# Triangle attention on one core: the engines' loop over two pairs a turn, x of a pair in two buffers

## The chip, the core and the metric

The kernel runs on one core of a Trainium2 chip. The core has five engines with a queue of instructions each: PE (TensorE, the matmuls; its weight loads are listed as PEld), DVE (VectorE), ACT (ScalarE), POOL (GpSimd) and SP (SyncE, which here issues the DMAs). They run side by side and wait for each other by semaphores. The metric is the device time of one execution in microseconds (us). [...]

## What is computed

x has 192 rows of 192 pixels with 64 channels. It is group normalised, and along each row runs an attention with 4 heads of 32 channels, with a bias that depends on the pixel pair, a gate and an output projection; x itself is added at the end. Cut to what matters:

```python
x = pairwise_repr                                   # the normalised x
bias = einsum('bijd,dh->bhij', x, w_b)
q, k, v = (einsum('brnd,dhe->brhne', x, w.reshape(d, h, dh)) for w in (w_q, w_k, w_v))
scores = einsum('brhie,brhje->brhij', q, k) * scale + bias[:, None]
attn = softmax(where(mask, scores, -1e9), axis=-1)
o = einsum('brhij,brhje->brhie', attn, v).transpose(0, 1, 3, 2, 4).reshape(b, n, n, h * dh)
return x_in + o * sigmoid(x @ w_g + b_g) @ w_o
```

## The kernel before

Two rows of x make a pair; there are 96 pairs. In a first stage of some 75 us x is loaded, transposed into x_all, which keeps all of it in SBUF, and normalised there, and the bias and a flag are worked out. The flag chooses between two versions of the main stage, one with and one without a guard on the softmax; `by_bound` reads it on each engine. With these inputs the version without a guard runs. The Else version stands behind it in the code.

The main stage is a pipeline over pairs, written as a function `step(p, turn4)` for each engine. `steps` (L271) calls it for the first steps one by one, then in a loop (`Fori`, L275) with DEEP = 4 steps a turn, then for the last ones one by one. With FIRST = -3, STEADY = 8 and LAST = 92 there are 11 steps in front, 21 turns and 6 steps behind. Each engine has its own loop with its own branch. PE issues 240 matmuls and 240 weight loads in a step.

In step p the engines do:

- PE: `project_qk(p + 2)` (L858), `gate(p + 1)` (L872), `project_v(p + 1)` (L882, counted in v_mm), `attend(p)` (L906), `score(p + 2)` (L844), `project_out(p - 2)` (L925).
- ACT: copies out of PSUM (o_sb, qk, v_keys) and exponentials (prob, e_gate).
- DVE: denominators (L674), scores plus bias (L652), `residual(p - 2)` (L687, which adds x_nat and writes o_out, counted in out_ok), reciprocals (L681).
- POOL: half of the probabilities times the exponential of the bias (L381), and the gating product (L375).
- SP (`moves`, L315): waits for out_ok, stores pair p - 2 (L320), loads x_nat of pair p from HBM (L324), waits for v_mm, which tells that PE has read pair p, and copies pair p + 4 from x_all to x_dup (`duplicate`, L307, two DMAs at L312).

x_dup holds a pair twice, once in each half of the partitions, as PE needs it. It has DEEP = 4 buffers, with a semaphore dup_in each. `project_qk` waits for the one of its pair (L849). Four pairs are copied ahead of the loop.

Of the kernel before, what the change touches and what calls it, by code (L numbers as in the profile page):

```python
# [18 lines left out]

def triangle_attention(nc, x, mask, w_q, w_k, w_v, w_g, b_g, w_b, w_o, out):  # L20
    _, N, _, C = x.shape
    H = w_b.shape[1]
    E = w_q.shape[1] // H
    HE = H * E
    NP = N // 2
# [2 lines left out]
    KC = 64  # L28
    CHUNKS = N // KC
    PAIR = K3 * C  # L30
    DEEP = 4
    GROUPS = 32
    CG = C // GROUPS
    GN_EPS = 1e-5
# [14 lines left out]
    CONSTS = 8  # L49
    assert TURNS == TB * XBLK and DUOS % DEEP == 0  # L50
    assert HE == P and 2 * C == P and KC * 2 == P and CHUNKS == 3 and H == 4 and NP % 2 == 0 and CG == 2

    ctx = ExitStack()
    with ctx:
        def sb(name, shape, dt=F32):
            return ctx.enter_context(nc.sbuf_tensor(name, shape, dt))

        def sem(name):
            return ctx.enter_context(nc.semaphore(name))
# [47 lines left out]
        waited = sb("waited", [P, WAITED])  # L107
        x_dup = sb("x_dup", [P, DEEP, 2, N])
        x_nat = sb("x_nat", [P, 2, PAIR])
# [76 lines left out]
        def x_rows(n, pairs):  # L186
            return x[0, 2 * n:2 * (n + pairs), :, :].rearrange("a b c -> (a b) c").rearrange(
                "(n p k) c -> p n (k c)", p=P, k=K3)

        x_pairs = x[0].rearrange("a b c -> (a b) c").rearrange("(n p k) c -> n p (k c)", p=P, k=K3)  # L190
# [26 lines left out]
        p_norm = sem("p_norm")  # L217
# [10 lines left out]

        dup_in = [sem(f"dup_in{four}") for four in range(DEEP)]
        nat_in = [sem(f"nat_in{par}") for par in range(2)]  # L230
        qk_mm = sem("qk_mm")
        qk_ok = sem("qk_ok")
        v_mm = sem("v_mm")
# [13 lines left out]
        out_ok = sem("out_ok")  # L247
# [7 lines left out]
        def after(eng, s, count):  # L255

            if not isinstance(count, int) or count > 0:
                eng.wait_ge(s, count)

        def runs(q):  # L260

            return not isinstance(q, int) or 0 <= q < NP
# [3 lines left out]
            first = 4 * DEPTH * (g // DEPTH) + g % DEPTH + 2 * DEPTH * half  # L266
            return x_all[:, :].rearrange("p (d w) -> p d w", w=2 * PAIR)[:, first:first + DEPTH + 1:DEPTH, :]

        FIRST, STEADY, LAST = -3, 8, NP - 4

        def steps(eng, step):  # L271

            for p in range(FIRST, STEADY):
                step(p, p % DEEP)
            with eng.Fori(0, (LAST - STEADY) // DEEP) as k:  # L275
                for d in range(DEEP):
                    step(DEEP * k + (STEADY + d), (STEADY + d) % DEEP)
            for p in range(LAST, NP + 2):
                step(p, p % DEEP)

        def by_bound(eng, run):

            eng.wait_ge(flag_ok, 1)
            safe = eng.value_load(flag[0:1, 0:1], min_val=0, max_val=1)
            with eng.If(safe == 1):
                run(False)
            with eng.Else():
                run(True)
# [3 lines left out]
        @block.sync  # L292
        def _(sp):
            loads = [(wq_sb[:, :], w_q), (wk_sb[:, :], w_k), (w_qk[C:P, :], w_k), (wv_in[0:C, :], w_v), (wv_in[C:P, :], w_v),
                     (wg_in[0:C, :], w_g), (wg_in[C:P, :], w_g), (wo_sb[:, :], w_o),
                     (bg_sb[:, :], b_g.rearrange("(p a) -> p a", a=1))]
            keys = mask.rearrange("a (p b) -> p (a b)", b=1)
            loads += [(wb_in[0:C, 0, :], w_b), (wb_in[C:P, 1, :], w_b)]
            loads += [(mask_u8[KC * r:KC * (r + 1), c:c + 1], keys[KC * c:KC * (c + 1), :]) for c in range(CHUNKS) for r in range(2)]
            for b in range(XBLK):  # L300
                if b >= 2:
                    for dst, src in loads[2 * (b - 2):2 * (b - 1)]:
                        sp.dma_start(dst, src).then_inc(w_in, 16)  # L303
                sp.dma_start(x_all[:, b * NBLK * PAIR:(b + 1) * NBLK * PAIR].rearrange("p (n w) -> p n w", n=NBLK),
                             x_rows(b * NBLK, NBLK)).then_inc(x_in[b], 16)

            def duplicate(q, four):  # L307

                odd = four % 2
                pair = x_all[C * odd:C * (odd + 1), bass.ds((q - odd) * PAIR, 2 * N)]  # L310
                for half in range(2):
                    sp.dma_start(x_dup[C * half:C * (half + 1), four, :, :].rearrange("p r n -> p (r n)"),  # L312
                                 pair).then_inc(dup_in[four], 16)

            def moves(guard):  # L315
                def step(p, turn4):
                    par = turn4 % 2
                    if runs(p - 2):
                        sp.wait_ge(out_ok, p - 1)
                        sp.dma_start(out_rows[bass.ds(p - 2, 1), :, :].rearrange("a p w -> p (a w)"),  # L320
                                     o_out[:, par, :]).then_inc(stored[par], 16)
                    if runs(p):

                        sp.dma_start(x_nat[:, par, :], x_pairs[bass.ds(p, 1), :, :].rearrange("a p w -> p (a w)")).then_inc(nat_in[par], 16)  # L324
                    if runs(p) and runs(p + DEEP):
                        sp.wait_ge(v_mm, p + 1)
                        duplicate(p + DEEP, turn4)
                steps(sp, step)

            for q in range(DEEP):  # L330
                sp.wait_ge(p_norm, 1 if q < 2 else 3)
                duplicate(q, q)
            by_bound(sp, moves)
            for par in range(2):
                sp.wait_ge(stored[par], 16 * NP // 2)
# [397 lines left out]
        def _(pe):  # L733
# [94 lines left out]
            def products(guard):  # L828
                def apart(q):

                    if not isinstance(q, int):
                        pe.nop(nofuse=True)
# [13 lines left out]
                        last.then_inc(s_mm[c - 1] if c > 0 else s_first, 1)  # L846

                def project_qk(q, four):
                    pe.wait_ge(dup_in[four], 8 * (q - four) + 32)  # L849
                    after(pe, s_ok[0], q)  # L850
                    if not guard:
                        after(pe, e_ok[0], q)
                    apart(q)
                    for a in range(2):
                        rows = slice(C * a, C * (a + 1))
                        for h in range(H):
                            cols = slice(h * E, (h + 1) * E)
                            last = pe.matmul(qk_ps[cols, a, :], w_qk[rows, cols], x_dup[rows, four, :, :].rearrange("p r n -> p (r n)"),  # L858
                                             start=True, stop=True, tile_position=(C * a, h * E))
                    last.then_inc(qk_mm, 1)  # L860
# [68 lines left out]
                def step(p, turn4):  # L929

                    par = turn4 % 2
                    if runs(p + 2):
                        project_qk(p + 2, (turn4 + 2) % DEEP)
                    if runs(p + 1):
                        gate(p + 1, (turn4 + 1) % DEEP)
                        project_v(p + 1, (turn4 + 1) % DEEP)
                    if runs(p):
                        attend(p, par)
                    if runs(p + 2):
                        score(p + 2)  # L940
                    if runs(p - 2):
                        project_out(p - 2, par)
# [27 lines left out]
```

## Time and profile before

| | |
|---|---|
| median of 3 runs | 875.0 us (869.38 to 882.47) |
| the profiled execution | 879.05 us |
| its span, first to last instruction | 877.2 us |
| busy: PE, PEld, DVE, ACT, POOL | 675.8, 471.4, 515.7, 499.7, 393.7 us |
| mean granted clock of PE | 0.924 |

An engine's busy time is a union of its instructions' times; matmuls overlap in the pipeline, so a busy PE is not a PE at its peak. Waits and branches run on an engine's sequencer and are not counted as busy. DMA packets are listed by queue; those of the kind "instruction" fetch the engines' own code.

### The profile page before, as it was taken

The numbers are of one execution on the slowest core, as the hardware profiler recorded it, in microseconds if no ns is written. First come the engines' busy times: TensorE is split into PE (matmuls) and PEld (weight loads), VectorE is DVE, ScalarE is ACT, GpSimd is POOL, SyncE is SP. The second block draws the span as 40 slices with busy tenths as digits, with TensorE's granted clock in tenths as the row PEclk, the third lists the DMA queues.
The fourth block names the chain that finished last, engine by engine and source line by source line (L and its number), as shares of the span: only waits on it lengthen the run. The fifth ranks groups of instructions, "written<-read, shape, count | busy, mean of one in ns | idle before, by whom it ended". The sixth has DMA issues, their size and how long they took to land.

```text
span 877.2 us, 53219 instructions
## 1 busy us (share of the span) xinstructions
PE 675.8 (77%) x23384; PEld 471.4 (54%) x23384; DVE 515.7 (59%) x802; ACT 499.7 (57%) x926; POOL 393.7 (45%) x347
## 2 busy tenths in 40 slices
PE   5786887687777877877777877876876877877884
PEld 4533665465555555555545655544654554655553
DVE  5784666645655654664655655655655556456565
ACT  4585765555655654665555655654655655556562
POOL 5522555434444443543544544534445445345452
PEclk9878999988989999989999989999989999889898
DMA  9510122211221211211212212212112112112211
GB/s 282 162 37 19 31 59 54 54 49 40 58 54 45 58 50 49 58 51 48 58 40 58 58 41 59 57 41 58 51 48 59 40 50 59 48 40 58 58 50 42
DMA packets 57204, 51.10 MB, mean 58 GB/s; under 512 B 7376, under 2 KB 56976, under 8 KB 56976
## 3 DMA queue, kind: packets, MB, share of 16 engines
q1 hardware_dynamic: 56976, 47.48, 20.3%
q8 instruction: 214, 3.51, 1.8%
q14 instruction: 14, 0.11, 0.0%
HBM read 19.14 MB, written 9.44 MB: 33 GB/s over the span
## 4 chain that ended last, share of the span: by engine, by line
PE 63%; issue 19%; DMA 6%; SPq 5%; DVE 4%; POOL 1%; ACT 1%; DVEq 0%; POOLq 0%
PE ps L906 26%; PE ps L844 11%; PE ps L858 10%; DMA x_dup<-x_all 5%; PE ps L882 4%; PE ps L925 4%; PE ps L872 4%; SPq L303 2%; SPq L324 2%; POOL prob L381 1%; DVE prob L652 1%; PE ps L789 1%; SPq L312 1%; PE ps L741 1%; DMA mask_u<-in_L_conv_mask 1%
## 5 line engine op out<-in xcount | busy, mean ns | idle before, releaser
L381 POOL TENSOR_TENSOR prob<-prob,ebias 128x384 f32<-128x384 f32 x192 | 267.1, 1412 | 342.3 <-ACT prob L481 342.3
L681 DVE RECIPROCAL rec<-den 128x192 f32<-128x192 f32 x192 | 245.3, 1319 | 0.0
L674 DVE SCALAR_TENSOR_TENSOR den<-e_gate,ps 128x192 f32<-128x192 f32 x192 | 62.4, 354 | 303.1 <-PE ps L906 302.9
L858 PE MATMUL ps<-x_dup,w_qk 64*32 64x384 f32 x1536 | 114.4, 566 | 108.9 <-issue 93.7
L906 PE MATMUL ps<-prob,ones_e 64*32 64x192 f32 x4608 | 152.7, 333 | 38.7 <-issue 38.6
L457 ACT ACTIVATE qk<-ps 128x768 f32<-128x768 f32 x96 | 77.9, 811 | 153.8 <-PE ps L858 152.1
L652 DVE TENSOR_TENSOR prob<-ps,bias 128x384 f32<-128x384 f32 x192 | 136.8, 753 | 26.4 <-PE ps L844 22.1
L906 PEld LDWEIGHTS ps<-prob,ones_e 64*32 64x32 f32 x4608 | 104.2, 110 | 68.9 <-issue 62.1
L906 PE MATMUL ps<-prob,v_keys 64*32 64x192 f32 x4608 | 130.9, 353 | 12.7 <-issue 4.0
L375 POOL TENSOR_TENSOR o_gated<-o_sb,rec 128x384 f32<-128x384 f32 x96 | 96.3, 1004 | 95.6 <-DVE rec L681 95.6
L844 PE MATMUL ps<-qk 32*64 32x192 f32 x4608 | 127.4, 340 | 5.0 <-issue 4.0
L487 ACT ACTIVATE prob<-prob 128x384 f32<-128x384 f32 x192 | 130.3, 679 | 0.0
L481 ACT ACTIVATE prob<-ps 128x384 f32<-128x384 f32 x192 | 115.1, 650 | 13.3 <-PE ps L844 8.0
L462 ACT ACTIVATE o_sb<-ps 128x192 f32<-128x192 f32 x96 | 31.8, 331 | 143.2 <-PE ps L906 143.2
L906 PEld LDWEIGHTS ps<-prob,v_keys 64*32 64x32 f32 x4608 | 88.8, 113 | 32.0 <-issue 27.6
L844 PEld LDWEIGHTS ps<-qk 32*64 32x64 f32 x4608 | 77.8, 131 | 51.0 <-issue 34.4
L858 PEld LDWEIGHTS ps<-x_dup,w_qk 64*32 64x32 f32 x1536 | 22.4, 111 | 133.7 <-issue 130.0
L882 PE MATMUL ps<-wv_in,x_dup 64*32 64x64 f32 (+1 forms) x3072 | 74.1, 268 | 0.9 <-issue 0.9
L882 PEld LDWEIGHTS ps<-wv_in,x_dup 64*32 64x32 f32 x3072 | 70.4, 117 | 6.7 <-issue 1.9
L872 PE MATMUL ps<-x_dup,wg_in 64*32 64x192 f32 x1536 | 70.9, 363 | 0.8 <-ACT prob L481 0.4
L925 PE MATMUL ps<-wo_sb,o_gated 128*32 128x64 f32 (+1 forms) x3072 | 63.1, 220 | 8.9 <-POOL o_gated L375 4.1
L925 PEld LDWEIGHTS ps<-wo_sb,o_gated 128*32 128x32 f32 x3072 | 47.9, 130 | 36.6 <-ACT o_sb L464 23.4
(103 smaller groups left out, 424.3 us busy)
## 6 DMA issues: line engine op xcount, KB each, us to landing
x_dup<-x_all SPq DMA_DIRECT2D x192, 96.0 KB, 2.8
x_all<-in_x SPq DMA_DIRECT2D x12, 768.0 KB, 6.9
x_nat<-in_x SPq DMA_DIRECT2D x96, 96.0 KB, 2.9
out<-o_out SPq DMA_DIRECT2D x96, 96.0 KB, 2.1
mask_u<-in_L_conv_mask SPq DMA_DIRECT2D x6, 0.1 KB, 5.4
wv_in<-in_L_conv_w_v SPq DMA_DIRECT2D x2, 32.0 KB, 6.0
wg_in<-in_L_conv_w_g SPq DMA_DIRECT2D x2, 32.0 KB, 6.1
wq_sb<-in_L_conv_w_q SPq DMA_DIRECT2D x1, 32.0 KB, 6.4
```

The lines of the kernel that those rows point to most:

```text
L375: pool.tensor_tensor(o_gated[:, par, :].rearrange("p (r n) -> p r n", r=2), o_sb[:, par, :, :], rec[:, par, :, :], ALU.mult).then_inc(og_o ...
L381: pool.tensor_tensor(tile, tile, six(ebias[:, :, :, :], part), ALU.mult).then_inc(p_high, 1)
L481: act.activation(six_in_banks(probs_of(par, HIGH), part), scored(HIGH, part), ACT.Exp).then_inc(e_ok[part], 1)
L487: act.activation(tile, tile, ACT.Exp).then_inc(p_low, 1)
L652: dve.tensor_tensor(six_in_banks(probs_of(par, LOW), part), scored(LOW, part), six_in_banks(bias[:, 0:H // 2, :, :], part), ALU.add).then_ ...
L681: dve.reciprocal(rec[:, par, r, :], den[:, r, :]).then_inc(rec_ok, 1)
L844: last = pe.matmul(block_ps(h, c)[half, :], qk[rows, 1, r, KC * c:KC * (c + 1)], qk[rows, 0, r, :], start=True, stop=True, tile_position=( ...
L858: last = pe.matmul(qk_ps[cols, a, :], w_qk[rows, cols], x_dup[rows, four, :, :].rearrange("p r n -> p (r n)"), start=True, stop=True, tile ...
L872: pe.matmul(gate_ps[cols, r, :], wg_in[rows, cols], x_dup[rows, four, r, :], start=True, stop=True, tile_position=(C * r, h * E))
L882: last = pe.matmul(v_ps[E * quarter:E * (quarter + 1), a, at:at + width], x_dup[rows, four, r, keys:keys + E], wv_in[rows, first:first + w ...
L906: last = pe.matmul((o_ps if values else sum_ps)[r][cols, :], values_of(par, c, h)[keys, :] if values else ones_e[keys, :], prob[keys, par, ...
L925: last = pe.matmul(out_ps[rows, half, at:at + cols.stop - cols.start], pixels[:, k, rows], wo_sb[:, cols], start=True, stop=True, tile_pos ...
```

## The change

The loop takes two pairs a turn (DEEP = 2), and x_dup has two buffers. Four steps fewer stand in front of the loop (STEADY = 4), so it now makes 44 turns over steps 4 to 91. With two buffers a pair's copy can start only when the pair two before it has been read. In SP's step the copy now comes first, for pair p + 3, behind a wait for v_mm of pair p + 1; then x_nat of pair p is loaded, with a wait for out_ok of its own; then pair p - 2 is stored. Two pairs are copied ahead in place of four. PE's count for dup_in rises by 16 a pair in place of 8, as each of the two semaphores now counts every second pair.

```diff
-    DEEP = 4
+    DEEP = 2
-        FIRST, STEADY, LAST = -3, 8, NP - 4
+        FIRST, STEADY, LAST = -3, 4, NP - 4
                 def step(p, turn4):
                     par = turn4 % 2
+                    if runs(p + 1) and runs(p + 3):
+                        sp.wait_ge(v_mm, p + 2)
+                        duplicate(p + 3, 1 - par)
+                    if runs(p):
+
+                        after(sp, out_ok, p - 1)
+                        sp.dma_start(x_nat[:, par, :], x_pairs[bass.ds(p, 1), :, :].rearrange("a p w -> p (a w)")).then_inc(nat_in[par], 16)
                     if runs(p - 2):
                         sp.wait_ge(out_ok, p - 1)
                         sp.dma_start(out_rows[bass.ds(p - 2, 1), :, :].rearrange("a p w -> p (a w)"),
                                      o_out[:, par, :]).then_inc(stored[par], 16)
-                    if runs(p):
-
-                        sp.dma_start(x_nat[:, par, :], x_pairs[bass.ds(p, 1), :, :].rearrange("a p w -> p (a w)")).then_inc(nat_in[par], 16)
-                    if runs(p) and runs(p + DEEP):
-                        sp.wait_ge(v_mm, p + 1)
-                        duplicate(p + DEEP, turn4)
             for q in range(DEEP):
-                sp.wait_ge(p_norm, 1 if q < 2 else 3)
+                sp.wait_ge(p_norm, 1)
                 duplicate(q, q)
                 def project_qk(q, four):
-                    pe.wait_ge(dup_in[four], 8 * (q - four) + 32)
+                    pe.wait_ge(dup_in[four], 16 * (q - four) + 32)
```

## Rows read from the trace of the kernel before

**Rows 1.** The page: the chain that ended last, shares of the span by engine.

```profile
PE 63%; issue 19%; DMA 6%; SPq 5%; DVE 4%; POOL 1%; ACT 1%; DVEq 0%; POOLq 0%
```

**Rows 2.** Source view of L275, the loop's branch: ns min/median/max, first and last start.

```profile
L275 PEldq COMPARE_BRANCH  x21: 83/3687/3892, 171.3 to 842.0; - x21
L275 DVEq COMPARE_BRANCH  x21: 50/56/67, 172.1 to 842.8; - x21
...
L275 ACTq COMPARE_BRANCH  x21: 40/45/54, 178.7 to 844.7; - x21
```

**Rows 3.** DMA view of 171.3 to 842: queue, kind, packets, MB, share.

```profile
q1 hardware_dynamic: 35840, 31.48, 18.0%
q8 instruction: 180, 2.95, 2.0%
```

**Rows 4.** The chain from 206 to 241 us: start us, us, what.

```profile
206.38 3.43 issue
...
212.69 3.43 PE ps L906 x96
...
217.90 0.81 PE ps L858 x16
...
219.03 0.38 PE ps L882 x29
...
219.53 1.46 PE ps L906 x51
220.99 0.62 issue
221.60 1.20 PE ps L906 x45
222.81 1.22 PE ps L844 x48
224.03 0.56 PE ps L925 x32
224.58 1.06 issue
...
240.55 3.46 issue
```

**Rows 5.** Windows: us, busy PE, PEld, DVE, ACT, POOL (count), PE clock, DMA, GB/s.

```profile
206.40:215.30 8.90, 5.42 (x135) 3.78 (x142) 3.30 (x4) 3.25 (x6) 3.47 (x3) 0.62 0.19 50
206.38:224.58 18.20, 13.97 (x480) 9.76 (x480) 9.63 (x15) 9.50 (x19) 7.56 (x7) 0.81 0.18 48
224.58:240.55 15.97, 12.78 (x481) 8.91 (x480) 9.57 (x15) 9.51 (x19) 7.58 (x7) 1.00 0.21 53
140.80:842.00 701.20, 550.05 (x20162) 386.76 (x20164) 402.96 (x587) 397.61 (x756) 316.85 (x252) 0.93 0.20 52
```

**Rows 6.** Waits of SP from 137 to 842: us in total, times, longest.

```profile
SPq L312 <- PE ps L882: 0.4, 1, 0.4
```

**Rows 7.** Timeline around 225 us: start, us, engine, line, operation.

```profile
225.09 0.35 DVE L687 TENSOR_TENSOR o_out<-ps,x_nat 128x192 f32<-128x192 f32 x1
...
226.72 1.74 SPq L312 DMA_DIRECT2D x_dup<-x_all  x2
```

**Rows 8.** The chain one turn later, from o_out to the next projection.

```profile
252.57 0.36 DVE o_out L687
...
253.67 1.09 SPq L324
...
255.54 3.33 DMA x_dup<-x_all
...
259.15 0.88 PE ps L858 x16
```

**Rows 9.** Source view of L312, the copies, from 137 to 842.

```profile
DMA to landing us min/median/max: 2.1/2.9/4.1
```

**Rows 10.** Timeline of PE in front of the loop: the projection of two steps.

```profile
110.89 0.88 PE L858 MATMUL ps<-x_dup,w_qk 64*32 64x384 f32 x16
...
141.21 0.88 PE L858 MATMUL ps<-x_dup,w_qk 64*32 64x384 f32 x16
```

## The prediction

> **What bounds the kernel now.** I read the chain of work first [rows 1]. PE carries 63% of it and "issue", time in which PE waits for nothing that the profile shows, 19%: some 167 us of 877. Nothing else carries more than 6%. So the question is what that issue time is.
>
> The loop's own instructions answer it [rows 2]. The backward branch (L275) takes a median of 56 ns on DVE, 45 on ACT, the like on POOL and SP, and 3687 ns on PE. The traffic on the instruction queues says why [rows 3]: from the first backward branch of PE to its last, 20 turns, queue q8 fetches 180 packets of 16 KB, nine a turn, and q14 has no row at all, though all five engines go round. The four small loops stay where they are; PE fetches its loop again in every turn.
>
> The chain of one turn, 206.38 to 240.55, shows what that costs [rows 4]. It opens with 3.43 us of issue at the branch and has shorter holes, of which two stand here, at 220.99 and 224.58, and three more follow in the turn at the same distance. Between two holes lie about 125 matmuls, 45 + 48 + 32 in the rows, each with its weight load. So a packet is about 250 instructions, and PE halts where it steps from one to the next: the next one is asked for too late. A turn issues 961 matmuls and 960 loads [rows 5] and some waits, between 7.5 and 8 packets; with one fetched ahead beyond the end that is the nine.
>
> [...] The first attention of the turn takes 3.43 us, the second 1.46 + 1.20 us without its hole [rows 4].
>
> The loop from 140.80 to 842.00 is 701.2 us for 84 steps, 8.35 each. In it DVE is busy 386.8 us, ACT 403.0, POOL 316.9 [rows 5]: 4.6, 4.8 and 3.8 us a step, none of them the bound.
>
> **The change, part by part.**
>
> *Two pairs a turn.* The loop's code halves, to about 990 instructions, four packets, five if it starts inside one, and one fetched ahead: six at most. Turns go from 21 to 44. All now hangs on whether PE still holds the first packet when it jumps back. The trace bounds this from both sides only. Nine packets in rotation are not held, and loops of the other engines, far shorter, are. Six lies between. So there are two prices.
>
> If the loop stays: no branch stall, no cold stretch, no holes. A step is then what the second step of the turn takes without its hole [rows 4]: from 217.90 to 224.58, less 0.62, 6.06 us. That is the lower bound of a step.
>
> If it is fetched again, each turn is the first half of a turn of today: branch stall, cold stretch, two pairs. From 206.38 to 224.58 that is 18.20 us, against 15.97 us for the second half [rows 5]: 9.10 us a step.
>
> *Two buffers for x_dup, fetched three pairs ahead.* Today the copies of pair p+4 are issued in SP's step p behind the store of p-2 and x_nat of p. After the change they stand in step p+1, first in it, behind x_nat of p and the store of p-2 of the step before. On the queue that is the same place. New is that the wait there is a real one: PE must have read the old pair (v_mm, which is counted after L882) one step later than today. Behind this wait on SP stand x_nat and the store, which nobody needs for a step or more. Today SP's wait for L882 costs 0.4 us in the whole loop [rows 6]. L882 ends 1.51 us after a step begins (219.03 + 0.38, from 217.90 on) [rows 4], and o_out ends 0.86 us into one: with a step due at 224.58, o_out runs 225.09 to 225.44, and the copies go out at 226.72, 2.14 us in [rows 7]. So v_mm is there first, with 0.6 us to spare: I cost it at nothing. If SP got rid of its store and x_nat sooner, 0.6 us is all that it could take.
>
> What is late next is this very chain. In the turn after, it shows whole [rows 8]: o_out from 252.57, then the store, x_nat (1.09 us of issue) and the copies, of which the last takes 3.33 us from 255.54, and the next projection at 259.15. That is 6.22 us from o_out's end (252.93); with the 0.86 us ahead of it a step can't be shorter than 7.1 us when it runs as slowly as here. The median copy lands 2.9 us after its issue, not 3.33 [rows 9]; with that, and a second copy that starts 0.6 us after the first one's 226.72 [rows 7], as an issue takes about that, it lands at about 230.2, 5.6 us after 224.58, and with the 0.28 us from landing to matmul of rows 8 a step is 5.9. Steps will therefore lie between PE's own 6.06 and the slow chain's 7.1. I take the middle, 6.6 us: with PE at 6.06 most steps have no slack left for a slow issue.
>
> *Fewer pairs in front.* Steps 4 to 7 move into the loop. They took 110.89 to 141.21, 30.3 us [rows 10]. The first pass through the loop is fetched like straight code: two steps at those 7.6 us in place of 6.6, +2 us. At the start only pairs 0 and 1 are copied ahead; pairs 2 and 3 are copied when the pair that has their buffer is read, while the pipeline fills. Each such copy needs about 3.8 us with its issue (0.6 and 2.9 us [rows 9], and the semaphore), and what PE does meanwhile covers some of it: between nothing and two times 3.8, and I take one, 4 us. The wait ahead of x_nat moves no instruction: today it stands behind the same count of out_ok. The semaphore's new count costs nothing.
>
> **The sum.** The 88 steps that the new loop covers take 30.3 + 701.2 = 731.5 us today. With the loop held: 88 x 6.6 + 2 + 4 = 587, 144.5 us less. The profiled execution took 879.05 us (877.2 us of span and 1.85 around it), 4 above the median of 875.0. So 734.5 on its own time and 730 on the median. Between the bounds of a step, 6.06 and 7.1, it is 683 to 774.
>
> **The rivals.**
>
> *PE fetches its loop again, at twice as many branches (slower).* For it: the trace holds no PE loop that came back without a fetch, and PE never asks for more than one packet ahead, as a memory of two packets would. Against it: nine packets in rotation miss in any memory that holds eight or fewer and replaces the oldest, so today's misses don't show a small one. It decides at six packets. Price: 88 x 9.10 + 4 = 805 in place of 731.5, +73: 948 us.
> [...]
>
> *The loop stays, but the copy chain runs at its slow end.* With PE faster every step needs its copies in time, where today the turn of rows 8 shows them in the chain and that of rows 4 does not. At 7.1 us a step, as in rows 8, to 7.4 with 0.3 us more (the slowest landing, 4.1 us, is 0.8 above the 3.33 there, and not every step draws it) it is 774 to 801 us. Against it: the copies don't grow, and the median landing is shorter [rows 9].
>
> *The branch finds its target, but each new packet is still fetched.* Then the pace is that of the unrolled steps, (141.21 - 110.89) / 4 = 7.6 us [rows 10]: 88 x 7.6 + 4 = 673, 58.5 less: 816 us.
>
> **How the numbers follow.** By the rows alone a memory of two to eight packets fits what is seen; six to eight hold the loop. I lean to it, since a loop of eight packets and one ahead misses by a single one, and the four other engines show that an engine can come back without a fetch. 0.59 for the forecast, 0.06 for the slow copy chain, 0.04 for fetching without the stall, 0.31 for fetching all again. The likeliest case's own range is 690 to 775. It holds only about 6 in 10, so the range reaches to the rival: 690 to 955. Faster by over 2% 0.68, within 2% 0.02, slower by over 2% 0.30; 2% is about what a measurement of this kernel can tell from no change.
>
> **What would show it.** Held: PE's branch (L275) under 0.1 us in the source view, next to no packets on q8 between PE's first and last branch in place of 180, a granted clock of 1.00 in the loop, steps of 6 to 7 us, and x_dup's DMA as PE's longest wait. Fetched again: 44 branches of 3.4 to 3.9 us, about 11 or 12 packets for four pairs, a lower mean clock. If the time falls but steps stay above 7 us, SP's waits say whether v_mm or o_out holds the copies. The forecast is wrong if PE's memory holds fewer than six packets.

## The result and the profile after

The changed kernel takes 664.98 us (median of 4 runs, 664.84 to 665.76) against 874.32 us before (median of 4): a ratio of 0.7622, 95% interval 0.7589 to 0.7655. The ratio is one of means, without a run of the kernel before, 882.47 us, that counts as slow. The profiled execution took 665.76 us, 213.3 less than the one before. So the loop of two pairs stays in PE's memory, as forecast, and the time lies 25 us below the range: the gain was forecast at 144.5.

The chain that ended last, shares of the span by engine, answers to [rows 1]:

```profile
PE 82%; issue 7%; DVE 4%; SPq 3%; DMA 2%; ACT 1%; POOL 0%; POOLq 0%; DVEq 0%
```

Issue has gone from 19% of 877 us to 7% of 664, 167 to 46 us. The source view of L275, ns min/median/max, answers to [rows 2]:

```profile
L275 PEldq COMPARE_BRANCH  x44: 83/215/246, 126.3 to 630.5; - x44
L275 DVEq COMPARE_BRANCH  x44: 50/56/67, 127.1 to 631.3; - x44
```

PE now branches 44 times and needs 0.215 us for it, not 3.69. The DMA view of the loop, 127.5 to 630 us, answers to [rows 3]; the row of q8, PE's instruction queue, is missing, where 180 packets stood (from the first branch, at 126.3, it is one packet):

```profile
q1 hardware_dynamic: 38528, 33.84, 25.2%
q14 instruction: 2, 0.02, 0.0%
```

One turn in the chain (start us, us, what), to be read beside [rows 4]:

```profile
250.10 0.81 PE ps L859 x16
250.90 0.33 PE ps L873 x16
251.23 0.38 PE ps L883 x29
251.61 0.11 issue
251.72 2.19 PE ps L907 x96
253.91 1.22 PE ps L845 x48
255.13 0.56 PE ps L926 x32
255.69 0.30 issue
255.99 0.88 PE ps L859 x16
256.87 0.33 PE ps L873 x16
257.19 0.37 PE ps L883 x26
257.56 0.32 issue
257.88 2.19 PE ps L907 x96
260.06 1.22 PE ps L845 x48
261.29 0.56 PE ps L926 x32
261.84 0.81 PE ps L859 x16
```

From 250.10 to 261.84 two steps take 11.74 us, 5.87 each, and nothing but PE and short holes stands in the chain. No hole, a time in which PE starts nothing, is over 0.32 us; the one of 0.30 follows the branch. The windows view of the whole loop answers to the last of [rows 5]: the granted clock is 1.00, and DVE and ACT are at 81 and 80% of the time. That clock is a share of full speed, and the traces show two levels of it: 0.50, as from 210 to 212 us before, and 1.00, as from 230 to 232 (windows view).

```profile
110.50:630.50 520.00, 486.10 (x21139) 372.30 (x21140) 420.75 (x617) 415.10 (x794) 334.07 (x264) 1.00 0.25 67
```

The 88 steps take 520.0 us where the same steps took 731.5: 211.5 of the 213.3 us. The rest is in the last steps, 33.4 us for 35.2. An estimate of where it came from: four steps took 33.54 us from branch to branch [rows 2] and take 23.45 now, in two turns, 10.1 less. The branch is 3.3 of that (3.69 less twice 0.215), and the first step after it 2.2 (8.09 from 209.81 to 217.90 [rows 4], less 5.86; the granted clock is 0.62 on the mean up to 215.30 [rows 5], the cold stretch of the prediction). The remaining 4.6 are left for the holes at the packets' ends and what they delay.

On SP's queue the step after 250.10 (timeline) and the landing of the copies (source view of L312) answer to [rows 7] and [rows 9]:

```profile
251.14 0.35 SPq L324 DMA_DIRECT2D x_nat<-in_x  x1
251.68 0.35 SPq L327 DMA_DIRECT2D out<-o_out  x1
252.26 1.13 SPq L312 DMA_DIRECT2D x_dup<-x_all  x2
```

```profile
DMA to landing us min/median/max: 2.0/2.1/4.0
```

The copies go out 2.16 us into this step (2.14 before; 2.27 on the mean of the loop), but land in a median of 2.1 us, not 2.9.

### The profile page after: what moved, and what is told of

The parts are those of the page before. It is cut to its first block, busy times and chain, and to the rows that moved or that the text cites. A ratio compares the mean times of both kernels' runs of the same rounds, so it can differ in the third digit from the quotient of the medians.

```text
span 663.9 us, 53822 instructions
## 1 busy us (share of the span) xinstructions
PE 585.1 (88%) x23384; PEld 438.1 (66%) x23384; DVE 512.5 (77%) x802; ACT 496.9 (75%) x926; POOL 394.8 (59%) x347
## 4 chain that ended last, share of the span: by engine, by line
PE 82%; issue 7%; DVE 4%; SPq 3%; DMA 2%; ACT 1%; POOL 0%; POOLq 0%; DVEq 0%
PE ps L907 31%; PE ps L845 18%; PE ps L859 13%; PE ps L926 8%; PE ps L883 6%; PE ps L873 5%; SPq L303 2%; DVE x_all L596 2%; DMA x_dup<-x_all 1%; DMA mask_u<-in_L_conv_mask 1%; SPq L304 1%; PE ps L742 1%; PE ps L790 0%; DVE bias_rows L608 0%; DVE rec L682 0%
## 5 line engine op out<-in xcount | busy, mean ns | idle before, releaser
L907 PE MATMUL ps<-prob,v_keys 64*32 64x192 f32 x4608 | 117.5, 327 | 21.2 <-issue 15.6
L907 PE MATMUL ps<-prob,ones_e 64*32 64x192 f32 x4608 | 117.4, 323 | 0.6 <-issue 0.6
L907 PEld LDWEIGHTS ps<-prob,v_keys 64*32 64x32 f32 x4608 | 83.8, 106 | 34.3 <-issue 33.9
L859 PE MATMUL ps<-x_dup,w_qk 64*32 64x384 f32 x1536 | 86.2, 504 | 20.0 <-issue 17.5
L907 PEld LDWEIGHTS ps<-prob,ones_e 64*32 64x32 f32 x4608 | 96.2, 105 | 0.9 <-issue 0.9
L926 PE MATMUL ps<-wo_sb,o_gated 128*32 128x64 f32 (+1 forms) x3072 | 60.7, 220 | 6.2 <-POOL o_gated L376 4.1
L475 ACT ACTIVATE e_gate<-ps,neg_bg 128x384 f32<-128x384 f32 x96 | 55.8, 582 | 4.7 <-PE ps L883 2.7
L883 PE MATMUL ps<-wv_in,x_dup 64*32 64x64 f32 (+1 forms) x3072 | 58.4, 248 | 0.7 <-issue 0.7
L883 PEld LDWEIGHTS ps<-wv_in,x_dup 64*32 64x32 f32 x3072 | 57.8, 106 | 1.6 <-issue 1.0
L873 PE MATMUL ps<-x_dup,wg_in 64*32 64x192 f32 x1536 | 53.4, 327 | 0.0
```

The costliest lines, as they stand in the source:

```text
L873: pe.matmul(gate_ps[cols, r, :], wg_in[rows, cols], x_dup[rows, four, r, :], start=True, stop=True, tile_position=(C * r, h * E))
L883: last = pe.matmul(v_ps[E * quarter:E * (quarter + 1), a, at:at + width], x_dup[rows, four, r, keys:keys + E], wv_in[rows, first:first + w ...
L907: last = pe.matmul((o_ps if values else sum_ps)[r][cols, :], values_of(par, c, h)[keys, :] if values else ones_e[keys, :], prob[keys, par, ...
L926: last = pe.matmul(out_ps[rows, half, at:at + cols.stop - cols.start], pixels[:, k, rows], wo_sb[:, cols], start=True, stop=True, tile_pos ...
```

## Experiments

Two questions were left: whether it is the loop's length that counts, and where its limit lies; and why a step takes 5.86 us and not 6.6.

**Four pairs a turn again, all else as changed.**

```diff
-            with eng.Fori(0, (LAST - STEADY) // DEEP) as k:
-                for d in range(DEEP):
-                    step(DEEP * k + (STEADY + d), (STEADY + d) % DEEP)
+            with eng.Fori(0, (LAST - STEADY) // 4) as k:
+                for d in range(4):
+                    step(4 * k + (STEADY + d), (STEADY + d) % DEEP)
```

> The changed kernel with the loop alone undone: four pairs a turn again (22 turns), still two buffers for x_dup and the new order on SP. Theory A (PE's loop of some 990 instructions is held and comes back without a fetch; one of 1,975 is not): the branch on PE takes 3.4 to 3.9 us again, about nine packets a turn are fetched on q8, a step takes about 8.35 us and the time is 665 + 88 x 2.5 = 885 us, between 860 and 895. Theory B (the earlier copies and the order on SP made the gain, the loop's length is a side matter): 665 to 700 us, whatever the branch does.

It took 915.38 us. PE's branch and the packets of q8 between the first and the last branch:

```profile
L275 PEldq COMPARE_BRANCH  x22: 83/3421/3805, 140.4 to 877.9; - x22
```

```profile
q8 instruction: 189, 3.10, 1.8%
```

Nine packets in each of 21 turns, 3.4 us a branch: theory A holds, and all of the gain comes with the loop's length. But the time is 20 us over theory A's 895, and 53 over the kernel before as timed on the same chip (862.75). The next run asks why.

**The kernel before, its loop moved.** Only STEADY = 8 becomes 4, so that the four-pair loop begins where it did in the run above, with four buffers and the old order.

```diff
-        FIRST, STEADY, LAST = -3, 8, NP - 4
+        FIRST, STEADY, LAST = -3, 4, NP - 4
```

> The kernel before with STEADY = 4 alone: four pairs a turn, four buffers and the old order on SP, but the loop begins at the same place of PE's code as in the run with four pairs and two buffers, which took 915 us. Theory P (it is the place of the loop in the packets that cost those 40 us: 125 instructions are left in its first packet in place of 222, so nine packets hold its code in place of eight and there is one hole more): 905 to 925 us here too. Theory Q (the two buffers and the new order cost them): 870 to 885 us here, as before the change.

915.36 us, 1.047 of before (1.041 to 1.053). The chain of one turn, beside [rows 4]:

```profile
426.25 3.41 issue
429.66 1.42 PE ps L858 x16
431.07 0.64 PE ps L872 x16
431.71 0.59 PE ps L882 x22
432.30 0.89 issue
```

A hole stands right behind the branch, after 54 matmuls with their loads (and some waits). There the loop's first packet ends: it holds 122 of the loop's instructions, where the kernel before has 222 (counted in the trace from the loop's first instruction to the hole; the holes after it follow every 256). The expectations have 125 for the 122, which changes none of the counts of packets. So the 1,975 instructions of the loop lie in nine packets and not eight. PE stands at one packet's end more, for 0.89 us in the rows above. Nine packets are fetched a turn all the same: before the change they are the loop's eight and one ahead, here they are the loop's own nine. The ninth holds only 61 of its instructions, and no tenth is fetched (189 packets in the 21 turns). As the two runs were on different chips, both were timed again on one:

> The kernel of loop4 once more, timed on the same chip as the next: on different chips they stood at 1.061 (one time) and 1.047 of the kernel before. If the two buffers and the new order on SP cost something while the loop is fetched, this one is 1 to 2% above the next, 925 us against 915; if the place of the loop is all, the two agree within 0.5%.

> The kernel before with STEADY = 4, timed on the same chip as the one ahead of it. As before_s4: 1.047 of the kernel before, 1.041 to 1.053.

1.0446 (1.037 to 1.052) and 1.0462 (1.040 to 1.053), 914.11 and 914.88 us: what costs here is that the loop begins four steps earlier. The two buffers and the new order on SP cost nothing that can be measured, and gain nothing, while the loop is fetched. By the traces of the kernel before and of its moved loop, 34.93 us a turn against 33.54, the new place makes up some 31 us for 88 steps; the four steps that moved from in front into the loop cost some 3 more (7.6 us each there [rows 10], 8.4 in the loop).

**How long the loop may be.** A first try put empty instructions at the end of PE's step:

> The changed kernel with 256 empty instructions (nop) on PE at the end of each step of the loop: the turn of two pairs grows from about 990 to 1,502 instructions, 5.9 packets, so six or seven with its ends, seven or eight with the one fetched ahead. What it tells is read from the branch and the packets, as the nops cost time of their own (an estimate of 3 to 10 us a step, from sequencer instructions of 21 to 50 ns in the trace that can partly run ahead). Theory A with a memory of eight packets: branch on PE as after the change, about 0.2 us, no packets on q8 during the loop. With a memory of six packets or fewer: 3.4 us and more a branch and seven or eight packets in each of 44 turns.

> The same with 384 nops a step: a turn of some 1,758 instructions, 6.9 packets, seven or eight with its ends, eight or nine with the one fetched ahead. With a memory of eight packets it stands at the edge: held (branch 0.2 us, no packets) if its ends lie well, else fetched in every turn (3.4 us and more, eight or nine packets). With a larger memory it is held in any case, with a smaller one it is fetched in any case. Where it is fetched, the copies show whether fetching slows them: theory F says x_dup lands in a median of 2.8 us as before the change, theory O (the order on SP made the copies faster) says 2.1 us as after it.

They took 667.60 and 665.54 us with the same 53,822 instructions in the trace as the changed kernel: the nops never became instructions, and the runs tell only that the result repeats. So small matmuls took their place, behind the waits of project_qk:

```diff
                     apart(q)
+                    if not isinstance(q, int):
+                        for _ in range(64):          # 80, 96
+                            pe.matmul(bank[0:E, QK_BANK, UW + 64:UW + 65], ident[0:C, 0:E], ident[0:C, 0:1],
+                                      start=True, stop=True, tile_position=(0, 0), skip_group_check=True)
```

> The changed kernel with 64 small matmuls more in each step of PE's loop (one column each, into a free corner of the projection's bank, read by nobody; each becomes two matmuls and two weight loads): the turn grows from 990 to 1,502 instructions, six or seven packets with its ends and one fetched ahead. They cost time of their own, an estimate of 2 to 5 us a step from the 10 to 20 ns by which the trace's short weight loads follow each other. A memory of eight packets: PE's branch stays at about 0.2 us and no packets pass on q8 during the loop; 850 to 1,100 us. A memory of six or fewer: a branch of 3.2 us and more in each of 44 turns and seven or eight packets a turn; over 1,050 us.

> The changed kernel with 80 small matmuls more a step: 1,630 instructions a turn. With 125 in its first packet the loop spans seven packets, (1,630 - 125) / 256 = 5.9 more, and one is fetched ahead: eight in all, as with 64 a step (1,502); with 96 (1,758) it spans eight and needs nine. A memory of exactly eight packets: held, a branch of about 0.2 us and no packets on q8 in the loop; about 1,330 us (44 x 2 x 6.1 x 80/64 us for the small matmuls, on 665). If instructions are what is counted and not whole packets, with a limit between 1,502 and 1,630: fetched, 3.2 us and more a branch.

> The same with 96 small matmuls a step: 1,758 instructions a turn, seven or eight packets with its ends, eight or nine with the one ahead. A memory of eight packets: held only if the loop spans seven, that is if it begins in the first 34 instructions of one; otherwise a branch of 3.2 us and more in every turn and eight or nine packets a turn. A larger memory: held.

Each of them became two matmuls and two weight loads: the source view of their line (L857) has 11,264 of both in the run with 64, which is 2 x 64 x 88, and the pages count 34,648 of both for 23,384 in the changed kernel. PE's branch in the three, with 64, 80 and 96 of them, each from its own source view, and the packets of q8 in the last:

```profile
L275 PEldq COMPARE_BRANCH  x44: 76/208/238, 137.1 to 1164.5; - x44
```

```profile
L275 PEldq COMPARE_BRANCH  x44: 76/208/245, 137.3 to 1311.3; - x44
```

```profile
L275 PEldq COMPARE_BRANCH  x44: 83/4817/5122, 140.7 to 1772.7; - x44
```

```profile
q8 instruction: 387, 6.34, 1.8%
```

With 1,502 and 1,630 instructions a turn the loop is held, with 1,758 it is not (387 packets in 43 turns, nine a turn). The first packet holds 122 of them, so the three loops lie in 1 + 1,380 / 256, 1 + 1,508 / 256 and 1 + 1,636 / 256 packets, rounded up seven, seven and eight. With the one fetched ahead: eight, eight, nine. In the run with 80 that one is in the trace: it is fetched at 135.72 us, before the first branch at 137.3, and no packet of q8 follows until the loop ends. So the traces fit a memory of eight packets of 256 instructions, of which the one ahead takes one: seven would have had to fetch with 80, and nine would have held the loop with 96. The times were 1199.71, 1346.66 and 1811.91 us; the first lies over its 850 to 1,100, since a small matmul cost more than I took it for: 6.1 us a step for 64, where the 10 to 20 ns of the estimate were a spacing of weight loads (48 of L906 in 0.86 us before, one of them 0.107, make 16 ns).

**The order on SP.** The store goes back ahead of x_nat:

```diff
-                    if runs(p):
-                        after(sp, out_ok, p - 1)
-                        sp.dma_start(x_nat[:, par, :], ...).then_inc(nat_in[par], 16)
                     if runs(p - 2):
                         sp.wait_ge(out_ok, p - 1)
                         sp.dma_start(out_rows[bass.ds(p - 2, 1), :, :]..., o_out[:, par, :]).then_inc(stored[par], 16)
+                    if runs(p):
+                        after(sp, out_ok, p - 1)
+                        sp.dma_start(x_nat[:, par, :], ...).then_inc(nat_in[par], 16)
```

> The changed kernel with the store of pair p-2 ahead of the load of x_nat again, as before the change; the loop stays. Theory F (instruction packets held up the copies before): x_dup lands in 2.1 us, the step stays 5.86 us, time 665 us within 0.5%. Theory O (the order of store and x_nat made the copies land 0.7 us sooner): landing 2.8 us, and with a slack of 0.67 to 1.05 us for the copies now, a step up to 0.1 us longer, 665 to 675 us.

664.35 us, ratio 0.7714 (0.765 to 0.778) on a chip where the kernel before took 862.75. The landing stays:

```profile
DMA to landing us min/median/max: 2.0/2.1/3.3
```

Theory O falls. For theory F the traces can be sorted: a copy either has an instruction packet of q8 in flight between its issue and its landing or not (start and duration of the packets against issue and landing of the copies). In the loop before, 151 copies had one and landed in a median of 2.96 us, 17 had none and took 2.17. In the run with 96 small matmuls, which has the new order and two buffers, it is 148 with 2.82 and 24 with 2.09 from the first branch to the last; with 80, where the loop is held, the median is 2.1. After the change none has one: 2.12. So the copies were slow in the traces of before because PE's code was being fetched at the same time. How the one holds up the other is not shown.

**How much room the copies have.** Each copy is cut into four DMAs in place of two, with PE's count doubled to fit:

```diff
                 for half in range(2):
-                    sp.dma_start(x_dup[C * half:C * (half + 1), four, :, :].rearrange("p r n -> p (r n)"),
-                                 pair).then_inc(dup_in[four], 16)
+                    for r in range(2):
+                        sp.dma_start(x_dup[C * half:C * (half + 1), four, r, :], pair[:, N * r:N * (r + 1)]).then_inc(dup_in[four], 16)
-                    pe.wait_ge(dup_in[four], 16 * (q - four) + 32)
+                    pe.wait_ge(dup_in[four], 32 * (q - four) + 64)
```

> The changed kernel with each copy of a pair cut into four DMAs in place of two: the same bytes, two more issues of about 0.55 us each on SP, so the last copy lands 1.1 us later. The trace shows 0.67 us from landing to the projection in one step and 1.05 us in the other, of which about 0.25 us is needed, and a step of 5.86 us. If that slack is real, the copies now set the step: about 2.3 us into the step plus three issues and a landing (1.65 + 2.1) plus 0.25 = 6.3 us, 0.45 x 88 = 40 us more, 705 us (between 680 and 720). If the copies had more room than the trace shows: 665 us.

684.89 us, 0.7848 of before (0.781 to 0.789): 20 us more, half of what was expected. The chain of one step:

```profile
412.03 0.49 SPq L313
...
412.66 0.51 SPq L313
...
413.30 0.51 SPq L313
...
413.86 1.97 DMA x_dup<-x_all
415.83 0.13 issue
415.96 0.88 PE ps L859 x16
```

Now the copies stand in the chain. From the first issue to the last landing they need 3.80 us, where two DMAs need 2.71, and a step takes 6.05 us (mean of the starts of its projections). The 3.80 is what was expected (1.65 + 2.1); but the first of them goes out 2.04 us into a step on the mean, not 2.3, and PE starts 0.13 us after the landing in one step and 0.28 in the other. That sums to 6.05 and not 6.3. The slack of 0.67 to 1.05 us in the changed kernel is real, and the copies are its next bound: 0.4 to 0.8 us behind PE by that slack less the 0.25 that is needed, 0.9 by this run, where 1.09 us more of copies made a step 0.19 longer.

## Why the prediction was right, and where it was wrong

*What the issue time was*: right. PE fetched its loop in every turn, and the holes were packet ends: the holes and the packets went together, 167 us of issue with 180 packets before, 46 us without them (chain and DMA view of after).

*Whether the loop stays*: right, but as a lean, at 0.59: the rows of before fitted any memory of two to eight packets, and the runs with 80 and 96 small matmuls fit eight. The count "six at most" was right too: 1 + 868 / 256, rounded up, makes five packets, and one ahead. The rival that fetches at every branch came out as a thing that can happen, at nine packets and not at six. A loop in seven packets came back in 0.208 us (the run with 80).

*The branch under 0.1 us*: it is 0.215. What PE does in the other 0.16 us over DVE's 0.056 stays open; it is 0.1 us a step. *x_dup's DMA as PE's longest wait* did not come either: from 137 to 620 us PE's matmuls have no wait for a DMA, only holes of at most 0.3 us.

*Where v_mm and the old order stand on SP*: right. The copies go out 2.16 us into the step, as computed (2.14), and v_mm is there before.

*"Steps will therefore lie between PE's own 6.06 and the slow chain's 7.1. I take the middle, 6.6 us"*: this is the step that failed. It is 5.86, under both bounds, and 88 x 0.74 = 65 us are nearly all of the 69 that were missing (213.3 less 144.5). Both terms were read where PE's code was being fetched, which is what the change takes away. The slow chain's landing of 3.33 us, and also the median of 2.9, were those of copies with an instruction packet beside them; without one it is 2.1, and with 17 copies the trace of before already showed it. Its x_nat, 1.09 us of issue, is of the same kind: from the first branch to the last that issue takes a median of 1.00 us in the 40 steps with a packet beside it, and 0.35 in the other 40. And 6.06 was a step with its hole taken out, but the matmuls around a hole run thin: attention is 1.46 + 1.20 = 2.66 us there and 2.19 without a hole. Of that 0.47 us the held loop gives some 0.3 back in short holes of its own (0.30 and 0.32 in the chain above), so 6.06 was 0.2 too long. The other 0.54 of the 0.74 is the copy chain, which needs 2.27 + 2.71 + 0.25 = 5.2 us and sets nothing. The prediction's own chain with the median landing came to 5.9, below PE's 6.06; only the one slow turn of [rows 8] lifted the step to 6.6. Even copies of 3.8 us, what they took before, make a step of 6.05 (four DMAs a pair), not 6.6: the middle was too far to the slow side as well.

*The start, +4 us*: nothing came. The projection that started at 110.89 [rows 10] starts at 110.99 after the change; PE waits twice for a copy in front of the loop, 0.69 and 1.32 us, and has made it up by there. *The first pass, +2*: its two steps take 15.95 us (110.99 to 126.94), 4.2 over the pace of the loop; small.

## What to carry to other kernels

Look at the packets of PE's instruction queue and at its branch before anything else is tuned in a loop: here the loop that did not fit cost a stall at the branch (3.69 us), a stretch at a lower granted clock behind it (0.62 over 8.90 us), a hole at most packets' ends (0.62 and 1.06 us in [rows 4]), and slower DMAs (copies that land in 2.96 us, not 2.17). By these runs a loop fits as long as the packets it touches and one ahead are at most eight. Worked out from that, the limit lies between 6 x 256 and 7 x 256 instructions, by the loop's place; 1,630 fitted and 1,758 did not. Where the loop did not fit, starting it four steps earlier cost 4.6%, most of it by its place. And when a change takes a disturbance away, price what remains from the rows that it did not touch, not from the median of those that it did.

## What the runs showed of the hardware

- PE's code behaves as in a memory of eight packets of 256 instructions, one of them the one fetched ahead: a loop in seven came back without a fetch (no packet of q8 between the first branch and the last, 80 small matmuls), one in eight fetched nine packets a turn (180 in 20 turns before, 387 in 43 with 96), and so did one in nine (189 in 21, four pairs a turn from step 4).
- A copy of 96 KB lands in a median of 2.1 to 2.2 us alone and of 2.5 to 3.0 with an instruction packet of 16 KB in flight (single ones 2.0 to 4.2; six runs whose loop is fetched).
- Code that runs only once has holes as well: eight of 0.28 to 0.98 us, 3.6 to 4.2 us apart, in the chain before from 110 to 142 us, and 7.6 us for an unrolled step [rows 10] against 5.86 in the held loop.
- In the run with 64 small matmuls a step the granted clock was 0.79 on the mean of the loop, between its levels 0.50 and 1.00, though PE was busy 1011 of 1027 us; this was not looked into.
